# One weight on another queue, and GpSimd's bias additions behind the first epsilons

### Which function is being tuned?

```python
def favorplus_features(x, proj, eps=1e-6):
    xw = jnp.einsum('bhtd,hmd->bhtm', x, proj)
    xw = xw - jnp.max(xw, axis=-1, keepdims=True)
    exp_part = jnp.exp(xw)
    x_norm_sq = jnp.sum(x * x, axis=-1, keepdims=True)
    return exp_part * jnp.exp(-0.5 * x_norm_sq) + eps
...
Q, K, V = (heads(Wq), heads(Wk), heads(Wv))          # heads(W): x @ W.T, 16 heads of 8
phiQ = favorplus_features(Q * scale, proj) / math.sqrt(m)
phiK = favorplus_features(K * scale, proj) / math.sqrt(m)
KV = jnp.einsum('bhtm,bhtd->bhmd', phiK, V)
Ksum = jnp.sum(phiK, axis=2)
num = jnp.einsum('bhtm,bhmd->bhtd', phiQ, KV)
den = jnp.einsum('bhtm,bhm->bht', phiQ, Ksum)[..., None] + EPS
attn = merge_heads(num / den) @ Wo.T + bo
...
x = _layernorm(x + attn)                              # x: (32, 56, 128) float32
```

### What does the change do?

Wk's load goes from SyncE's queue to ScalarE's, where it is the first. The loads of the output weight and bias go from ScalarE's queue to SyncE's, behind the second part of xT and ahead of the input rows. GpSimd adds epsilon for tiles 0 and 1 first; then it waits for the output constants and the input rows, and each of its four bias additions comes behind the epsilon of an odd tile (1, 3, 5, 7) where they came ahead of those of tiles 0 to 3.

```diff
@@ block.sync
             sp.dma_start(projT[:, :], a["projT"]).then_inc(proj_loaded, 16)
-            for i, n in enumerate(("Wq", "Wk")):
-                sp.dma_start(wqk[:, i, :], a["L0_attn_" + n]).then_inc(qk_weights_loaded, 16)
+            sp.dma_start(wqk[:, 0, :], a["L0_attn_Wq"]).then_inc(qk_weights_loaded, 16)
...
             for dst, src in CONSTS:
                 sp.dma_start(dst, src).then_inc(consts_loaded, 16)
             load_xT(1)
+            for dst, src in OUT_CONSTS:
+                sp.dma_start(dst, src).then_inc(out_weights_loaded, 16)
             sp.wait_ge(zero_made, 1)
@@ block.gpsimd
-            pool.wait_ge(out_weights_loaded, 16 * len(OUT_CONSTS))
-            pool.wait_ge(x_loaded, 64)
-            for q in range(PAIRS // QT):
-                part = res[:, q * QT:(q + 1) * QT]
-                pool.tensor_tensor(part, part, bo_b[:, :].unsqueeze(1).broadcast_to([P, QT, D]), ALU.add).then_inc(a_x_biased, 1)
-                key_epsilon(q, q % 2)
-            for t in range(PAIRS // QT, PAIRS):
+            for t in range(PAIRS):
                 key_epsilon(t, t % 2)
+                if t == 1:
+                    pool.wait_ge(out_weights_loaded, 16 * len(OUT_CONSTS))
+                    pool.wait_ge(x_loaded, 64)
+                if t % 2 == 1 and t // 2 < PAIRS // QT:
+                    part = res[:, t // 2 * QT:(t // 2 + 1) * QT]
+                    pool.tensor_tensor(part, part, bo_b[:, :].unsqueeze(1).broadcast_to([P, QT, D]),
+                                       ALU.add).then_inc(a_x_biased, 1)
@@ block.scalar
-            for dst, src in OUT_CONSTS:
-                act.dma_start(dst, src).then_inc(out_weights_loaded, 16)
+            act.dma_start(wqk[:, 1, :], a["L0_attn_Wk"]).then_inc(qk_weights_loaded, 16)
```

### Where does the old version spend its time?

How to read it: one execution, slowest core, us unless ns; L and a number is a source line. 1 busy time by engine, 2 the same in 40 slices (tenths; PEclk the granted TensorE clock), 3 DMA queues, 4 the chain that set the end, 5 groups by cost and what they waited for, 6 DMA issues and landing times.

```text
span 450.9 us, 10353 instructions
## 1 busy us (share of the span) xinstructions
PE 382.2 (85%) x3237; PEld 301.2 (67%) x3238; DVE 311.9 (69%) x967; ACT 228.9 (51%) x590; POOL 138.2 (31%) x189
## 2 busy tenths in 40 slices
PE   7699999987999999999999898441399999999700
PEld 4366656664777888778886665340399999999700
DVE  2699999976777666776566336779467777777626
ACT  2355565555544555544554315453166666666504
POOL 4341112200000100001100120306746777776441
PEclk9899999999999999999999999755599999999955
DMA  6999910000365556665550150411111111112063
GB/s 135 212 256 220 381 50 1 1 1 1 85 178 152 139 148 186 167 185 140 138 138 1 42 146 0 133 55 12 25 33 40 43 48 45 48 40 49 17 185 83
DMA packets 33972, 44.64 MB, mean 99 GB/s; under 512 B 12650, under 2 KB 26733, under 8 KB 33932
## 3 DMA queue, kind: packets, MB, share of 16 engines
q1 hardware_dynamic: 31404, 39.72, 33.8%
q0 software_dynamic: 2240, 4.28, 3.8%
q10 hardware_dynamic: 288, 0.13, 0.1%
HBM read 38.74 MB, written 5.70 MB: 99 GB/s over the span
## 4 chain that ended last, share of the span: by engine, by line
PE 77%; DVE 8%; DMA 4%; ACT 3%; POOL 3%; issue 2%; SPq 2%; DVEq 0%; ACTq 0%; POOLq 0%
PE PS L1236 14%; PE PS L1052 9%; PE PS L1033 9%; PE PS L1005 9%; PE PS L1246 7%; PE PS L980 6%; PE PS L1017 4%; PE PS L936 4%; PE PS L1122 2%; PE PS L971 2%; PE PS L947 2%; PE PS L929 2%; POOL turned L614 2%; DMA wide<-in_x 2%; DMA wide<-expert_rows 1%
## 5 line engine op out<-in xcount | busy, mean ns | idle before, releaser
L1236 PE MATMUL PS<-xgT,arena 128*128 128x128 f32 x560 | 70.3, 280 | 0.0
L1236 PEld LDWEIGHTS PS<-xgT,arena 128*128 128x128 f32 x560 | 67.5, 197 | 0.0
L731 ACT ACTIVATE mid<-PS,nm 128x500 f32<-128x500 f32 x48 | 31.9, 673 | 55.2 <-DVE nm L1391 55.2
L1378 DVE COPY turned<-PS 128x500 f32<-128x500 f32 x48 | 32.5, 677 | 37.2 <-PE PS L1005 37.1
L1005 PE MATMUL PS<-ident,arena 125*128 125x125 f32 x384 | 51.2, 274 | 2.3 <-ACT turned L717 1.6
L1033 PEld LDWEIGHTS PS<-arena,mid 125*64 125x64 f32 x768 | 43.0, 137 | 8.4 <-issue 8.3
L1005 PEld LDWEIGHTS PS<-ident,arena 125*128 125x128 f32 x384 | 41.3, 141 | 7.4 <-issue 2.7
L875 ACT ACTIVATE turned<-PS,b1c 128x128 f32<-128x128 f32 x140 | 39.9, 368 | 11.6 <-PE PS L1236 10.1
L1033 PE MATMUL PS<-arena,mid 125*64 125x128 f32 x768 | 44.7, 273 | 0.0
L568 POOL TENSOR_TENSOR rm_all<-rs,nm 128x1 f32<-128x1 f32 x16 | 3.7, 234 | 133.7 <-DVE nm L1391 133.7
L1672 DVE SCALAR_TENSOR_TENSOR turned<-PS,b1c,turned 128x128 f32<-128x128 f32 x140 | 39.4, 344 | 7.3 <-PE PS L1236 3.9
(11 more groups left out here) (218 smaller groups left out, 667.8 us busy)
## 6 DMA issues: line engine op xcount, KB each, us to landing
arena<-in_ctx SPq DMA_DIRECT2D x32, 672.0 KB
w1s<-in_L_ffn_W SPq DMA_DIRECT2D x8, 512.0 KB, 7.0
arena<-in_ctx SPq DMA_DIRECT2D x32, 78.0 KB
arena<-in_L_ffn_W SPq DMA_DIRECT2D x8, 256.0 KB, 4.9
x_rows<-xnT SPq DMA_DIRECT2D x2, 1024.0 KB, 7.0
wide<-expert_rows SPq DMA_DIRECT2D x8, 256.0 KB, 5.9
wide<-in_x SPq DMA_DIRECT2D x2, 448.0 KB
out<-wide SPq DMA_DIRECT2D x8, 112.0 KB
```

What stands on the lines that cost most here:

```text
L1236: last = pe.matmul(PS[:, 1 + 2 * u + half, c * P:(c + 1) * P], w1t[:, u, half * F + c * P:half * F + (c + 1) * P], xgT[:, u], start=True, ...
```

### How long did it take before?

| what | value |
|---|---|
| time, median of 3 runs (lowest to highest) | 451.37 us (450.81 to 451.44) |
| the profiled execution: its own time, its span | 452.93 us, 450.9 us |
| TensorE busy | 382.2 us (85% of the span) |
| VectorE, ScalarE, GpSimd busy | 69%, 51%, 31% |
| chain that ended last, by engine | TensorE 77%, VectorE 8%, DMA 4%, ScalarE 3%, GpSimd 3% |
| SyncE starts to issue projT, Wq, Wk, first xT | 0.81, 1.29, 1.77, 2.26 us |
| ScalarE starts to issue woT, bo_b | 0.81, 1.24 us |
| L980 of tile 3 on TensorE, at 25.98 us in the chain | 1.72 us |
| TensorE busy from 30 to 45 us, in 15 us | 14.90 us |

### Did it help?

New time over old: 0.9909, so faster.

| | before | changed |
|---|---|---|
| median | 451.39 us (4 runs, 450.81 to 451.44) | 447.32 us (4 runs, 446.55 to 447.47) |
| ratio, 95% interval | | 0.9909 (0.9892 to 0.9926) |
| the profiled execution: its time, its span | 452.93 us, 450.9 us | 447.4 us, 445.7 us |
| TensorE busy, share of span | 382.2 us, 85% | 381.4 us, 86% |

The kernel is 4.1 us faster. TensorE does the same work in both. Most lines of the changed kernel stand one further down: L936 is now L937, L980 is L981, L918 is L919, L544 is L545; the bias addition L551 is L555.

A forecast was written before the change was run, and what follows sets the result against it. The prediction took TensorE to bound attention, with only waits before 22 us open to the change. Its terms, 0.5 + 2.3 + 0.8 = 3.6 us off 451.4, gave 447.8 us, range 446.6 to 449.6.

The forecast's parts named there:

- TensorE alone bounds attention behind its first tiles: Attention stage: once the pipeline runs, waits are TensorE alone; only waits before 22 us change, and the gain reaches the end.
- The composite products 0.5 us earlier: Start of attention: key weight issued about a microsecond earlier, query weight then arrives last; products start about 0.5 us earlier.
- The epsilon first saves 2.3 us of idle time: Tile 0: epsilon runs from about 14.4 to 15.45 us, TensorE goes on near 15.5 instead of 17.80; 2.3 us saved.
- Most of the clock dip goes: Feature product of tile 2, 2.50 us where the next took 1.72: most of the dip goes, 0.8 us counted.
- Bias additions behind odd tiles cost nothing: GpSimd in attention: additions move into mostly idle time; tile 0's residual needs the first only three tiles later.
- The forecast's strongest way to slower: Running tiles: GpSimd's four additions hold up VectorE, up to 1.2 us each, clock dip stays: 453.4 us; chance of slower 0.03.
- The sum of 3.6 us: Whole kernel: 0.5 for the start, 2.3 for the epsilon and 0.8 for the clock dip make 3.6 us saved.

### Why was the prediction right, and which terms it had too small?

The main cause of the measured 4.1 us is that the first epsilon no longer waits behind the input rows, so that TensorE, which bounds attention, stands 0.48 us instead of 2.67 before the key-value sums of tile 0 and keeps its clock. The moved loads add to this, but only because the epsilon is out of the way: with the loads moved and GpSimd's order left alone the kernel took 454.59 us beside 451.2 before, and with the epsilons first and the loads left alone 450.26 us; with both it took 446.79 us beside 450.88. So once the loads are moved, GpSimd's order is worth 7.8 us in the medians; with the loads of before it is worth 0.9 us, which its interval does not tell from nothing.

- **TensorE alone bounds attention behind its first tiles, so a lead made there reaches the end.** Right. The lead was 4.46 us at tile 1, 4.38 behind attention and 4.06 at the last scatter, and the medians differ by 4.07. That the last two agree so closely is in part luck, since the two profiled executions themselves differ by 5.5 us in time. The 0.4 us given back are four products near 285 us that took 1.13 us instead of 0.67, as they did in some traces of either kernel.
- **The composite products 0.5 us earlier, because the key weight goes out a microsecond earlier and the query weight then arrives last.** The direction was right, the size was not, nor which load would come last: they started 1.32 us earlier (3.74 for 5.06), of which 1.03 us was left at the exponential of tile 0. The step took it for granted that the query weight would still land as long after its issue as before, 3.1 us. It landed after 2.1, and the key weight, 3.2 us under way before, after 1.9, so that VectorE's pblk, the other operand of the products, was ready last. (With the loads of before, two more traces had the query weight landing after 2.5 and 2.6 us, so a part of its gain may be chance.) With the key weight put back on SyncE's queue the products started at 3.95 us, and with the output weight and bias put back at the start at 3.73, so either half of the move would have done.
- **The epsilon first saves 2.3 us of idle time.** Right: 2.19 us. The exponential ended at 13.32, the epsilon ran from 13.40 to 14.44, TensorE went on at 14.58.
- **Most of the clock dip goes, worth 0.8 us.** Right, and too small: all of it went, and it was worth 1.24 us. The granted clock was 1.00 from 18 to 22 us, where it had been 0.63 and 0.52 (the lower level, 1.2 GHz, is 0.50). VectorE, for whose sake the term was kept to one product, did not bind. The dip went with TensorE's idle time: with a gap of 0.48 us there was none, with 2.67 us tile 1 followed tile 0 after 6.19 us instead of 4.95, and with 3.93 us (the loads moved, GpSimd's order left alone) after 7.76. With the kernel before and nine products of zeros in TensorE's gap the clock stayed at 1.00 and tile 1 came after 4.95 us; the gap would have been shorter in that execution, 1.87 us, but the mean granted clock of all ten executions was 0.927 or more, where nine of 21 of the kernel before had less. The Trainium skill, page "TensorE: Matmul & The Clock Gate", section "What's actually happening", says that the slow clock is the default and activity lifts it; the traces agree, as the clock was 1.00 where products of zeros kept TensorE busy.
- **Bias additions behind odd tiles cost nothing.** Nearly so. GpSimd's first addition (19.39 us, 1.27 long) stood beside a small VectorE operation, the forming of the offset that is subtracted before the exponential, and that took 1.29 us where it takes 0.19 alone. The forecast's strongest way to slower had priced such a hold-up at up to 1.2 us for each of four additions. But VectorE had slack for it: from tile 1 to the end of attention only 4.46 - 4.38 = 0.08 us were lost. Before, the same stretch was there (1.24 us at 15.46), so it had only moved.
- **The sum of 3.6 us.** It came to 4.07. The two terms that were too small, 0.5 for the start and 0.8 for the clock, miss 0.5 and 0.4 us, and the loss near 285 us takes back 0.4. So the forecast is 0.5 us off where its two sizes are 0.9 off: a part of their error was hidden by a term that it did not have.

Two things stay open. First, the epsilons put first with the loads left alone showed a lead of 2.5 us behind attention in the trace but only 0.9 us in the medians of ten and 21 runs. Behind attention that trace lies 1.9 us behind the changed kernel's: the composite products start 1.23 us later, and the way from there to the exponential is 0.66 us longer (9.18 for 8.52). Why the medians of the two (450.26 and 446.79 us) lie 3.5 us apart was not found. Two observations bear on it. In the eight traces the way from the composite products to the exponential took 7.23 to 9.18 us, so the start of a single execution can shift by almost 2 us. And of the 21 runs of before, the nine with a mean clock below 0.927 have a median of 451.9 us, the other twelve one of 450.4. The one trace of before has 0.925 and the dip; if the others have a shorter gap and no dip, a change that removes the gap shows less in the medians than in the traces, and one that lengthens it more (with the loads alone moved, 3.4 us in the medians and 2.0 in the trace). That was not seen in a trace.

Second, the split of the 4.1 us into 2.19, 1.24 and 1.03 us is that of one pair of executions, and the times do not confirm it; in the changed kernel's second trace the first sums began at 14.02 and not 14.58.

### What carries over to other kernels?

An in-order helper engine must not take a wait for something late (here rows landing at 15.2 us) ahead of a small piece of work that the bound engine needs early: put the piece first, then the wait. Two improvements of one chain need not add: an earlier start is worth nothing, or less than nothing, while a later gate doesn't move, and 0.86% lost plus 0.17% gained came to 0.99% gained once both were in. Price the idle time of TensorE with what follows it: here a gap of 2.67 us carried 1.24 us of slow clock behind it. And compare traces at milestones, since the span's end had a wait that wandered by almost 3 us.

### What did the runs show of the hardware?

- What a small load takes to land at the start depends on what else is issued there. The key weight (64 KB) took 3.1 to 3.2 us in the three traces in which it was issued behind the query weight with the output weight and bias beside it, and 1.9 to 2.1 us in the five in which it went first on ScalarE's queue or those two were issued later. The query weight took 2.5 to 3.1 us in the first three and 1.8 to 2.4 in the others. The Trainium skill, page "DMA: Bandwidth & Descriptors", section "Issuing engines are not separate DMA queues", says that loads of all issuing engines share the same 16 DMA engines and another queue saves only issue time. The traces agree: with the output weight and bias issued later, the key weight led to the same start of the sums on ScalarE's queue and third on SyncE's (14.58 and 14.60 us).
- The same four composite products took 3.78, 3.25 and 2.56 us in executions that started them at 3.74, 3.77 and 3.73 us. Four products of the same shape take 1.72 us in attention at a granted clock of 1.00. Likewise ten matmuls of zeros at the start took 2.50 us, and eighteen of the same form in the filled gap 2.17. The granted clock is listed as 1.00 over the start too, so there it does not tell the level; the durations fit the lower one, left sooner or later.
- A gap of TensorE cost more than its length: 2.67 us of idle time were followed by a low clock until 22 us, which cost 1.24 us, and 3.93 us by one until past 24 us (0.76 from 24 to 26 us), which cost 7.76 - 4.95 = 2.81 us.
- VectorE's addition of two small tiles (128x32) that started while GpSimd added over 128x512 elements ended within 0.1 us of it: it took 1.28 or 1.29 us instead of 0.19, in each of the five traces with the epsilons first.
